# Mean layers: two destination blocks summed with dense edge-count matrices instead of gathered rows

## The chip, the core and the metric

One core of a Trainium2 chip. The metric is the device time of one execution in microseconds (us), the median over runs. A profile is one execution taken by the hardware profiler: "span" is the time from its first to its last instruction. The engines are TensorE (PE; PEld is its weight load), VectorE (DVE), ScalarE (ACT), GpSimd (POOL) and SyncE (SP); ACT, SP and POOL also issue DMAs.

## The reference

The input is x (3125 nodes x 256), and 50000 edges src, dst sorted by dst. Two layers of a graph network run one after the other; each adds a graph convolution, a linear attention and a feed-forward part to x. The change touches only the graph convolution of the first one, which itself has three mean layers:

```python
def _sage_conv(x, src, dst, Wl, bl, Wr, num_nodes):
    msg = x[src]
    agg = jax.ops.segment_sum(msg, dst, num_segments=num_nodes)
    deg = jax.ops.segment_sum(jnp.ones((src.shape[0],), x.dtype), dst, num_segments=num_nodes)
    mean = agg / jnp.maximum(deg, 1.0)[:, None]
    return jnp.einsum('nd,od->no', mean, Wl) + bl + jnp.einsum('nd,od->no', x, Wr)
...
dst = jnp.minimum((3125 * jax.random.uniform(jax.random.fold_in(_gk, 3), (50000,)) ** 2.0).astype(jnp.int32), 99999)
```

The square makes low destinations heavy. Of the 25 blocks of 125 destinations the first ones hold 10194, 4139, 3222, 2695 and 2350 edges, the last two 1056 and 975. Edges are taken in tiles of 128 and groups of four tiles, 98 groups. In the sorted list block 0 lies in groups 0 to 19, block 1 in 19 to 27, block 2 in 27 to 34 and the last block ends in group 97. A group that holds a block border is visited once for each of the two blocks.

## The kernel before

The setup loads edges and x, turns the edge lists so that an edge is a partition (idx for src, dstf for dst), finds for each block its first and last group (qrun, read by `group_range`), normalises x into h and stores it as the table tab[0] in DRAM. In SBUF, h shares its place with x1_all.

A mean layer L works on POOL, SP, PE, DVE and ACT at once. POOL runs through all 98 groups: for each it waits for a free place in the ring G (28 slots, seven groups; `s_free`), and issues four indirect DMAs (L551), each of which gathers 128 rows of tab[L] by 128 indices. SP turns each landed group into one step of `s_landed`. DVE builds for each tile a 128x125 one-hot of the destinations within the block (`one_hots`, L738). PE waits for the group and for the one-hots, and adds one-hot x gathered rows into the block's PSUM bank (`add`, L1362); the gathered rows carry a column of ones, so the last column counts edges. A matmul with zeros ends the block's sum (L1402, `s_sum`).

`layer` calls `body(b, ...)` for b = 0 to 27 and staggers the work: body b sums block b, makes the mean, transposes and weight products of block b - 1 and what follows for block b - 2 (softmax pieces in layer 0, normalisations in layer 2) and b - 3 (the router in layer 2). ACT applies ReLU into ho and stores it as a row block of tab[L + 1]; it fetches the block's own rows from tab[L] with a DMA (`own_rows`). POOL starts layer L + 1 when all 25 blocks are stored (`s_stored`). After layer 2, PE starts the feed-forward part (L1465); its gelu on ACT (L1189) writes into G and first waits until POOL has left the third layer (`s_gathers_done`). Then comes the second graph layer, whose own gathers (L571) are not changed.

The first wait of PE on a group, and what it frees:

```python
def add(b, q, first):
    pe.wait_ge(s_landed[L], q + 1)
    for u in range(U):
        pe.wait_ge(s_onehot[L], (q + b) * U + u + 1)
        m = pe.matmul(sums_of(L, b), oh[:, u, :], G[:, ring(q, u), 0:D + 1].rearrange("p a d -> p (a d)"),
                      start=first and u == 0, stop=False, skip_group_check=True)
        if u:
            m.then_inc(s_summed[L], 1)
        elif not first:

            m.then_inc(s_free[L], 1)
```

## Time and profile before

| | |
|---|---|
| median of 3 runs | 3157.11 us (3152.36 to 3158.59) |
| the profiled execution | 3150.92 us |
| its span | 3149.2 us |
| mean granted TensorE clock | 0.849 |
| busy, share of the span | PE 73%, PEld 50%, DVE 48%, ACT 11%, POOL 51% |

Busy time of PE is modelled from pipelined matmuls and is no measure of its peak. The span holds the three mean layers up to about 1720 us, and the feed-forward part and the second graph layer behind them.

### The profile page before, as it was taken

The numbers are of one execution on the slowest core, as the hardware profiler recorded it, in microseconds if no ns is written. First come the engines' busy times: TensorE is split into PE (matmuls) and PEld (weight loads), VectorE is DVE, ScalarE is ACT, GpSimd is POOL, SyncE is SP. The second block draws the span as 40 slices with busy tenths as digits, with TensorE's granted clock in tenths as the row PEclk, the third lists the DMA queues.
The fourth block names the chain that finished last, engine by engine and source line by source line (L and its number), as shares of the span: only waits on it lengthen the run. The fifth ranks groups of instructions, "written<-read, shape, count | busy, mean of one in ns | idle before, by whom it ended". The sixth has DMA issues, their size and how long they took to land.

```text
span 3149.2 us, 45454 instructions
## 1 busy us (share of the span) xinstructions
PE 2311.3 (73%) x8275; PEld 1561.1 (50%) x8276; DVE 1511.0 (48%) x4282; ACT 351.9 (11%) x832; POOL 1607.1 (51%) x1642
## 2 busy tenths in 40 slices
PE   1467899756778956787777998877666666676787
PEld 0345566534556734565554665444444444445444
DVE  6233455423334422455455924641566666662455
ACT  0000111100001100011111232321000000002222
POOL 0777777577777667777550001321777765520000
PEclk9878999978899987899888998878777777765788
DMA  4333344333344433333221001001544533310000
GB/s 145 101 108 113 118 123 126 89 105 110 117 119 125 118 98 107 112 118 116 88 85 28 7 16 30 18 13 28 127 127 126 131 99 94 95 45 2 8 16 16
DMA packets 149659, 265.24 MB, mean 84 GB/s; under 512 B 45506, under 2 KB 98801, under 8 KB 149614
## 3 DMA queue, kind: packets, MB, share of 16 engines
q0 software_dynamic: 75264, 207.23, 23.5%
q1 hardware_dynamic: 51600, 35.15, 3.9%
q10 hardware_dynamic: 22750, 22.40, 2.3%
q14 instruction: 34, 0.28, 0.0%
q8 instruction: 11, 0.18, 0.0%
HBM read 248.44 MB, written 16.23 MB: 84 GB/s over the span
## 4 chain that ended last, share of the span: by engine, by line
POOL 35%; issue 22%; PE 20%; DVE 12%; SPq 3%; DVEq 3%; DMA 2%; ACT 2%; POOLq 1%; ACTq 0%
POOL G L551 28%; POOL G L571 6%; PE PS L1362 5%; PE PS L1598 2%; PE PS L1652 2%; DVE bigv L839 1%; DVE bigv L841 1%; PE PS L1665 1%; DVE oh L992 1%; POOL bigv L559 1%; PE PS L1586 1%; SPq L461 1%; PE PS L1572 1%; PE PS L1565 1%; DVE bigx L1094 1%
## 5 line engine op out<-in xcount | busy, mean ns | idle before, releaser
L551 POOL DMA_INDIRECT G<-tab,idx x1176 | 1120.8, 953 | 527.5 <-issue 469.8
L1362 PE MATMUL PS<-G,oh 128*125 x2928 | 845.6, 442 | 413.6 <-SPq L439 339.3
L1362 PEld LDWEIGHTS PS<-G,oh 128*125 128x125 f32 x2928 | 598.4, 214 | 629.4 <-issue 535.4
L738 DVE TENSOR_SCALAR oh<-iota,boff,dstf 128x125 f32<-128x125 f32 x1464 | 444.9, 362 | 780.6 <-PE PS L1362 712.8
L571 POOL DMA_INDIRECT G<-gtab,idx x392 | 415.1, 1059 | 278.0 <-issue 114.9
L1598 PE MATMUL PS<-bigq,oh 128*125 x976 | 363.1, 535 | 107.7 <-DVE oh L992 107.7
L1598 PEld LDWEIGHTS PS<-bigq,oh 128*125 128x125 f32 x976 | 243.0, 261 | 170.0 <-issue 119.1
L559 POOL TENSOR_TENSOR bigv<-bigv 125x512 f32<-125x512 f32 x25 | 35.5, 1421 | 376.0 <-DVE bigv L896 376.0
L985 DVE TENSOR_TENSOR bigq<-G,bigq x122 | 150.2, 1231 | 28.8 <-issue 28.5
L1586 PE MATMUL PS<-tabh,bigq 125*128 (+1 forms) x488 | 70.3, 188 | 108.1 <-DVE bigq L965 105.1
L1586 PEld LDWEIGHTS PS<-tabh,bigq 125*128 (+1 forms) x488 | 46.4, 103 | 175.0 <-issue 156.6
L1141 ACT ACTIVATE rT<-PS 128x500 f32<-128x500 f32 x75 | 44.2, 589 | 466.9 <-PE PS L1372 465.5
L965 DVE TENSOR_SCALAR bigq<-bigq,dcol (+1 forms) x122 | 45.0, 369 | 101.3 <-SPq L505 55.3
L1414 PE MATMUL PS<-wA,rT 128*125 128x256 f32 x300 | 90.4, 426 | 1.8 <-ACT rT L1141 1.8
L992 DVE TENSOR_TENSOR oh<-iotab,dstf 128x250 f32 (+1 forms) x244 | 91.3, 412 | 0.6
L1465 PE MATMUL PS<-bigk,wB 128*128 (+1 forms) x224 | 87.4, 548 | 4.6 <-issue 4.4
L1473 PE MATMUL PS<-wB,G 128*125 128x256 f32 x400 | 88.2, 381 | 0.0
L1417 PE MATMUL PS<-wA,rT 128*125 128x256 f32 x300 | 85.6, 408 | 0.0
L1171 ACT ACTIVATE ho<-PS 125x256 f32<-125x256 f32 x50 | 19.2, 384 | 581.2 <-PE PS L1417 581.2
L1665 PE MATMUL PS<-wB,bigq 64*125 64x256 f32 x200 | 64.0, 472 | 27.1 <-DVE bigx L1094 21.5
L1473 PEld LDWEIGHTS PS<-wB,G 128*125 128x125 f32 x400 | 74.6, 188 | 13.1 <-issue 2.0
L1652 PE MATMUL PS<-bigk,wB 128*128 (+1 forms) x168 | 72.2, 590 | 9.4 <-ACTq L1294 9.4
(332 smaller groups left out, 2461.2 us busy)
## 6 DMA issues: line engine op xcount, KB each, us to landing
G<-tab,idx POOLq DMA_INDIRECT x1176
bigq<-drow SPq DMA_DIRECT2D x98, 125.0 KB
st<-tab ACTq DMA_DIRECT2D x75, 125.0 KB
G<-gtab,idx POOLq DMA_INDIRECT x392
tab<-ho ACTq DMA_DIRECT2D x50, 125.0 KB
bigq<-in_x_dram SPq DMA_DIRECT2D x5, 625.0 KB
tab<-bigx SPq DMA_DIRECT2D x5, 625.0 KB
xs<-in_x_dram ACTq DMA_DIRECT2D x25, 125.0 KB
```

What stands on the lines that cost most here:

```text
L551: pool.indirect_dma_start(out=G[:, t % SLOTS, 0:D], out_offset=None, in_=tab[L][:, :], in_offset=bass.IndirectOffsetOnAxis(ap=idx[:, t:t + ...
L571: pool.indirect_dma_start(out=G[:, t % SLOTS, :], out_offset=None, in_=gtab[:, :], in_offset=bass.IndirectOffsetOnAxis(ap=idx[:, t:t + 1], ...
L738: dve.tensor_scalar(oh[:, u, :], iota[:, :], boff[:, ds(b, 1)], dstf[:, ds(q % NG * U + u, 1)], ALU.add, ALU.is_equal).then_inc(s_onehot[L ...
L985: dve.tensor_tensor(w[:, :, 0:D].rearrange("p u (h f) -> p u h f", h=4), G[:, ds(q % AHEAD * U, U), 0:D].rearrange("p u (h f) -> p u h f", ...
L992: dve.tensor_tensor(oh[:, u:u + 2, :], iotab[:, ds(b % 2, 1), :].broadcast_to((128, 2, P)), dstf[:, ds(q % NG * U + u, 2)].rearrange("p (u ...
L1362: m = pe.matmul(sums_of(L, b), oh[:, u, :], G[:, ring(q, u), 0:D + 1].rearrange("p a d -> p (a d)"), start=first and u == 0, stop=False, s ...
L1414: pe.matmul(O, rT[:, 0, c * P:c * P + P], WrT[:, L, c, :], start=(c == 0), stop=False)
L1473: x = pe.matmul(B[4 + k][0:P, 0:D], hT[:, m, k * P:k * P + P], w2[:, m, :], start=False, stop=(m == HC - 1))
L1586: m = pe.matmul(PS[:, ds(4 + n % 2, 1), 24 * u:24 * u + 24].rearrange("p a h -> p (a h)"), ohT[:, ds(n % 2, 1), u * ET:u * ET + ET].rearra ...
L1598: pe.matmul(S, oh[:, u, :], wh[:, ds(n % 2 * U + u, 1), :].rearrange("p a d -> p (a d)"), start=False, stop=False, skip_group_check=True). ...
L1652: m = pe.matmul(to[:, 0:n], w, xlT[:, c, ds(g * TOK, n)], start=(c == 0), stop=(c == KC - 1))
L1665: pe.matmul(B[bank + e // 2][0:P, e % 2 * D:e % 2 * D + D], ffh[7 + e][0:64, k * P:k * P + P], eW3[0:64, e, :], start=True, stop=True)
```

## The change

For blocks 0 and 1 (ND = 2) the setup builds on chip a matrix of edge counts, 125 destinations x 3125 sources. For each tile of these blocks DVE makes a one-hot of the destinations (ohD) and one of the sources (ohS, 3126 wide, two buffers, which lie in G), both bf16; PE multiplies them in seven matmuls into seven PSUM banks. DVE reads the banks out with their row sums (the degrees), PE transposes the matrix in 25 pieces, and DVE and ACT copy the pieces to adjr (block 0) and adjs (block 1). SP keeps both in DRAM (adj), and loads the next one into adjr in five pieces as the pieces are used. In each mean layer, blocks 0 and 1 are then summed by 25 f32 matmuls of adjr with x1_all, which holds the layer's input rows: ReLU now writes there and not into ho, and `own_rows` is a copy on ACT in place of a DMA.

POOL gathers from block 2's first group (base) on, in rounds of two halves of seven groups; the number of rounds is worked out on chip, rounded up. The indices of a half are copied to idxc by POOL itself. It starts when the counting has ended (`s_count_sum`). After a layer's body PE frees seven more places. Besides, x comes and the first table goes over two DMA queues (SP and ACT), the weights of the setup are loaded behind that, and w1 and w2 of the feed-forward part, whose place adjr takes, are loaded in layer 2. Some semaphores are merged.

```diff
...
+        def relative_range(eng, b):
+
+            return [eng.value_load(qrel[0:1, k, ds(b, 1)], min_val=0, max_val=NB * NG) for k in range(2)]
+
...
-            for g in range(5):
+            for g in range(0, 5, 2):
                 sp.dma_start(xin[0:P, 5 * g:5 * g + 5, :], I["x"].rearrange("(b p) d -> p b d", p=P)[:, 5 * g:5 * g + 5, :]).then_inc(s_x[g], 16)
...
-            sp.dma_start(w1[:, :, :], I["L0_ffn_w1"].rearrange("(c p) d -> p c d", p=128)).then_inc(s_ffn_w, 16)
-            sp.dma_start(w2[:, :, :], I["L0_ffn_w2"].rearrange("(c p) d -> p c d", p=128)).then_inc(s_ffn_w, 16)
...
             sp.wait_ge(s_runs, 3)
-            turn = [0] + [sp.value_load(turns[0:1, k:k + 1], min_val=TURNS, max_val=2 * NB * TURNS) for k in range(1, 3)]
+            sp.wait_ge(s_adjT_dve, 4)
+            sp.wait_ge(s_adjT_act, 3)
+            sp.dma_start(adj[0].rearrange("p (c n) -> p c n", c=NB), adjr).then_inc(s_adj_kept, 16)
+            sp.wait_ge(s_adjT_dve, 7)
+            sp.wait_ge(s_adjT_act, 7)
+            sp.dma_start(adj[1].rearrange("p (c n) -> p c n", c=NB), adjs).then_inc(s_adj_kept, 16)
+            sp.wait_ge(s_adj_kept, 32)
+            rounds = sp.value_load(turns[0:1, 4:5], min_val=2, max_val=NB * TURNS)
             for L in LAYERS:
-                with sp.Fori(turn[L % 2], turn[L % 2 + 1]) as k:
+                for o in range(L * ND, L * ND + ND):
+                    if o:
+                        for k in range(PIECES):
+                            sp.wait_ge(s_adj_used, (o - 1) * PIECES + k + 1)
+                            sp.dma_start(adjr[:, 5 * k:5 * k + 5, :], adj[o % ND].rearrange("p (c n) -> p c n", c=NB)[:, 5 * k:5 * k + 5, :]).then_inc(s_adj_in[k], 16)
+                with sp.Fori(0, rounds) as k:
                     for t in range(AHEAD):
-                        sp.wait_ge(s_slots[L // 2][t], k * 64 + 64)
+                        if L == 1:
+                            sp.wait_ge(s_slots[0][t], rounds * 64 + (k * 64 + 64))
+                        else:
+                            sp.wait_ge(s_slots[L // 2][t], k * 64 + 64)
                         sp.sem_inc(s_landed[L], 1)
...
-            pool.wait_ge(s_runs, 3)
+            pool.wait_ge(s_runs, 5)
+
+            pool.wait_ge(s_count_sum, ND)
+            pool.memset(G[:, :, D:GR], 1.0).then_inc(s_consts, 1)
+            base = pool.value_load(qrun[0:1, 0, ND:ND + 1], min_val=0, max_val=NB * NG)
+            rounds = pool.value_load(turns[0:1, 3:4], min_val=1, max_val=NB * TURNS)
             for L in LAYERS:
                 if L == 0:
                     pool.wait_ge(s_table0, 5 * 16)
                 else:
                     pool.wait_ge(s_stored, L * NB * 16)
-                groups = pool.value_load(turns[0:1, 0:1], min_val=NG, max_val=NB * NG)
-                with pool.Fori(0, groups, NG) as q:
-                    for g in range(NG):
-                        pool.wait_ge(s_free[L], q + (g + 1))
-                        pool.sem_inc(s_taken, 1)
-                        for u in range(U):
-                            t = g * U + u
-                            pool.indirect_dma_start(out=G[:, t % SLOTS, 0:D], out_offset=None, in_=tab[L][:, :],
-                                                    in_offset=bass.IndirectOffsetOnAxis(ap=idx[:, t:t + 1], axis=0)).then_inc(s_slots[L // 2][g % AHEAD], 16)
-                pool.wait_ge(s_landed[L], groups)
+
+                def indices(half, j):
+                    pool.tensor_copy(idxc[:, half, :], idx[:, ds((base + j) % NG * U, SLOTS)]).then_inc(s_idx, 1)
+                indices(0, 0)
+                with pool.Fori(0, rounds) as k:
+                    for half in range(2):
+                        pool.wait_ge(s_idx, rounds * (2 * L) + (k * 2 + (L + half + 1)))
+                        for g in range(AHEAD):
+                            j = k * (2 * AHEAD) + (half * AHEAD + g)
+                            pool.wait_ge(s_free[L], j + 1)
+                            pool.sem_inc(s_taken, 1)
+                            if g == AHEAD - 1:
+
+                                indices(1 - half, j + 1)
+                            for u in range(U):
+                                t = g * U + u
+                                pool.indirect_dma_start(out=G[:, t, 0:D], out_offset=None, in_=tab[L][:, :],
+                                                        in_offset=bass.IndirectOffsetOnAxis(ap=idxc[:, half, t:t + 1], axis=0)).then_inc(s_slots[L // 2][g], 16)
+                pool.wait_ge(s_idx, rounds * (2 * L + 2) + (L + 1))
+                pool.wait_ge(s_landed[L], rounds * (2 * AHEAD))
                 pool.sem_inc(s_gathers_done, 1)
...
+            dve.tensor_tensor(tf[:, 13:14], qs[:, NB - 1:NB], qg[:, ND - 1:ND], ALU.subtract).then_inc(s_runs_step, 1)
+            dve.wait_ge(s_runs_step, 16)
+            dve.tensor_scalar(tr[:, 0:1], tf[:, 13:14], 2 * AHEAD - 0.5, 1.0 / (2 * AHEAD), ALU.add, ALU.mult).then_inc(s_runs_step, 1)
             dve.wait_ge(s_runs_step, 17)
+            dve.tensor_copy(tri, tr[:, 0:1]).then_inc(s_runs_step, 1)
+            dve.wait_ge(s_runs_step, 18)
+            dve.tensor_copy(tr[:, 1:2], tri).then_inc(s_runs_step, 1)
+            dve.wait_ge(s_runs_step, 19)
+            dve.tensor_tensor(tr[:, 2:3], tr[:, 1:2], tr[:, 0:1], ALU.is_gt).then_inc(s_runs_step, 1)
+            dve.wait_ge(s_runs_step, 20)
+            dve.tensor_tensor(tf[:, 3:4], tr[:, 1:2], tr[:, 2:3], ALU.subtract).then_inc(s_runs_step, 1)
+            dve.wait_ge(s_runs_step, 21)
+            dve.tensor_scalar(tf[:, 4:5], tf[:, 3:4], 2.0, None, ALU.mult).then_inc(s_runs_step, 1)
...
+            dve.wait_ge(s_iota, 13)
+            dve.wait_ge(s_row_kept, 16)
+            for b in range(ND):
+
+                def src_one_hots(q):
+                    for u in range(U):
+                        t = ds(q % NG * U + u, 1)
+
+                        dve.wait_ge(s_counted, (q + b) * U + (u + 1))
+                        dve.tensor_scalar(ohD[:, u, :], iota[:, :], boff[:, b:b + 1], dstf[:, t], ALU.add, ALU.is_equal).then_inc(s_src_onehot, 1)
+                        dve.tensor_scalar(ohS[u % 2], siota, srcf[:, t], None, ALU.is_equal).then_inc(s_src_onehot, 1)
+                q0, q1 = group_range(dve, b)
+                with dve.Fori(q0, q1) as q:
+                    src_one_hots(q)
+                dve.wait_ge(s_count_sum, b + 1)
+                for k in range(7):
+                    n = min(512, N - 512 * k)
+                    dve.tensor_scalar(counts[b][:, 512 * k:512 * k + n], B[k][0:P, 0:n], 0.0, 0.0, ALU.add, ALU.add, accum_out=degd[:, b, k:k + 1]).then_inc(s_count_out, 1)
...
+            for i in range(0, 7 * ND, 2):
+                b, k = divmod(i, 7)
+                n = min(4, NB - 4 * k)
+                dve.wait_ge(s_turned, 16 + i + 1)
+                dve.tensor_copy((adjr, adjs)[b][:, 4 * k:4 * k + n, :], B[i % 8][0:P, 0:n * P].rearrange("p (c n) -> p c n", c=n)).then_inc(s_adjT_dve, 1)
...
-                        dve.wait_ge(s_summed[L], (q + b) * (U - 1) + max(u, 1))
-                        dve.tensor_scalar(oh[:, u, :], iota[:, :], boff[:, ds(b, 1)], dstf[:, ds(q % NG * U + u, 1)], ALU.add, ALU.is_equal).then_inc(s_onehot[L], 1)
...
                     dve.wait_ge(s_sum, g + 1)
+                    if isinstance(b, int) and b < ND:
+                        dve.sem_inc(s_mean, 2)
+                        dve.tensor_scalar(st[0:P, 1, :], S[:, 0:D], degd[:, b, 8:9], None, ALU.mult).then_inc(s_mean, 1)
+                        return
...
+            for g in range(1, 5, 2):
+                act.dma_start(xin[0:P, 5 * g:5 * g + 5, :], I["x"].rearrange("(b p) d -> p b d", p=P)[:, 5 * g:5 * g + 5, :]).then_inc(s_x[g], 16)
...
+            for g in range(1, 5, 2):
+                act.wait_ge(s_normed, 5 * g + 5)
+                act.dma_start(tabb[0][:, 5 * g:5 * g + 5, :], h[0:P, 5 * g:5 * g + 5, :]).then_inc(s_table0, 16)
+            for i in range(1, 7 * ND, 2):
+                b, k = divmod(i, 7)
+                n = min(4, NB - 4 * k)
+                act.wait_ge(s_turned, 16 + i + 1)
+                act.activation((adjr, adjs)[b][:, 4 * k:4 * k + n, :], B[i % 8][0:P, 0:n * P].rearrange("p (c n) -> p c n", c=n), ACT.Copy).then_inc(s_adjT_act, 1)
...
-                def own_rows(t):
-                    act.wait_ge(s_ownT, L * NB + t + 1)
-                    act.dma_start(st[0:P, 0, :], tab[L][ds(t * P, P), :]).then_inc(s_own_in, 16)
-
                 def x_rows(t):
                     act.wait_ge(s_ln1, t * 12 + 1)
                     act.dma_start(xs[:, :], I["x"][ds(t * P, P), :]).then_inc(s_x_rows, 16)
+
+                def own_rows(t):
+                    act.activation(st[0:P, 0, :], blk(x1_all, t), ACT.Copy).then_inc(s_own_in, 1)
 
...
                         if sums:
                             own_rows(t + 1)
+                        if L == 2 and isinstance(b, int) and b == ND:
+                            act.wait_ge(s_adj_used, 3 * ND * PIECES)
+                            act.dma_start(w1[:, :, :], I["L0_ffn_w1"].rearrange("(c p) d -> p c d", p=128)).then_inc(s_ffn_w, 16)
+                            act.dma_start(w2[:, :, :], I["L0_ffn_w2"].rearrange("(c p) d -> p c d", p=128)).then_inc(s_ffn_w, 16)
...
                         if L < 2:
                             act.wait_ge(s_rows, L * NB + t + 1)
-                            if L or not isinstance(b, int) or b > 1:
-                                act.wait_ge(s_stored, (L * NB + t) * 16)
-                            act.activation(ho[0:P, :], psO[0:P, 0:D], ACT.Relu).then_inc(s_relu, 1)
+                            act.activation(blk(x1_all, t), psO[0:P, 0:D], ACT.Relu).then_inc(s_relu, 1)
                             act.wait_ge(s_relu, L * NB + t + 2)
-                            act.dma_start(tab[L + 1][ds(t * P, P), :], ho[0:P, :]).then_inc(s_stored, 16)
+                            act.dma_start(tab[L + 1][ds(t * P, P), :], blk(x1_all, t)).then_inc(s_stored, 16)
...
+            pe.sem_inc(s_counted, 2)
+            pe.wait_ge(s_runs, 5)
+            pe.wait_ge(s_edgeT_out, 8)
+            for b in range(ND):
+
+                def count(q, first):
+                    for u in range(U):
+                        pe.wait_ge(s_src_onehot, ((q + b) * U + (u + 1)) * 2)
+                        for k in range(7):
+                            n = min(512, N - 512 * k)
+                            m = pe.matmul(B[k][0:P, 0:n], ohD[:, u, :], ohS[u % 2][:, 512 * k:512 * k + n], start=first and u == 0, stop=False, skip_group_check=True)
+                        m.then_inc(s_counted, 1)
+                q0, q1 = group_range(pe, b)
+                if b:
+                    pe.wait_ge(s_count_out, 7 * b)
+                count(q0, True)
+                with pe.If(q1 > q0 + 1):
+                    with pe.Fori(q0 + 1, q1) as q:
+                        count(q, False)
+                for k in range(7):
+                    n = min(512, N - 512 * k)
+                    m = pe.matmul(B[k][0:P, 0:n], zrow[:, 0:P], zrow[:, 0:n], start=False, stop=True, skip_group_check=True)
+                m.then_inc(s_count_sum, 1)
+            pe.wait_ge(s_count_out, 7 * ND)
+            for i in range(7 * ND):
+                b, k = divmod(i, 7)
+                if i >= 8:
+                    pe.wait_ge((s_adjT_dve, s_adjT_act)[i % 2], (i - 8) // 2 + 1)
+                for c in range(4 * k, min(NB, 4 * k + 4)):
+                    m = pe.transpose(B[i % 8][0:P, (c - 4 * k) * P:(c - 4 * k) * P + P], counts[b][:, c * P:c * P + P], ident[0:P, 0:P])
+                m.then_inc(s_turned, 1)
+            pe.wait_ge(s_adjT_dve, 7)
+            pe.wait_ge(s_adjT_act, 7)
...
                 def body(b, sums, rows_, after, later):
+                    gathered = sums and not (isinstance(b, int) and b < ND)
                     if sums:
-                        q0, q1 = group_range(pe, b)
 
                         pe.wait_ge(s_mean, (L * NB + b) * 3 + 1)
+                    if gathered:
+                        q0, q1 = relative_range(pe, b)
                         add(b, q0, True)
+                    elif sums:
+                        S = PS[0:P, (L * NB + b) % 2, 0:D]
+                        for c in range(NB):
+                            k, i = divmod(c, NB // PIECES)
+                            if i == 0 and L * ND + b:
+                                pe.wait_ge(s_adj_in[k], (L * ND + b) * 16)
+                            if L and b == 0 and c in (0, NB - 1):
+                                pe.wait_ge(s_relu, L * NB + (c > 0))
+                            m = pe.matmul(S, adjr[:, c, :], x1_all[:, c, :], start=(c == 0), stop=(c == NB - 1))
+                            if i == NB // PIECES - 1:
+                                m.then_inc(s_adj_used, 1)
...
-                    if sums:
+                    if gathered:
                         with pe.If(q1 > q0 + 1):
                             with pe.Fori(q0 + 1, q1) as q:
                                 add(b, q, False)
+                    if sums:
                         pe.matmul(sums_of(L, b), zrow[:, 0:P], zrow[:, 0:D + 1], start=False, stop=True, skip_group_check=True).then_inc(s_sum, 1)
...
                 layer(pe, body)
-                swept = pe.value_load(turns[0:1, 4:5], min_val=0, max_val=1)
-                for k in range(NB - AHEAD):
-                    pe.wait_ge(s_landed[L], swept * ((NB - 1) * (NG - 1) + k + 1) + NG)
+                for k in range(AHEAD):
+                    pe.wait_ge(s_landed[L], pe.value_load(turns[0:1, 6 + k:7 + k], min_val=1, max_val=NB * NG))
                     pe.sem_inc(s_free[L], 1)
...
```

## Rows read from the trace of the kernel before

**Rows 1.** The page: chain by engine; groups: busy, mean ns | idle before

```profile
POOL 35%; issue 22%; PE 20%; DVE 12%; SPq 3%; DVEq 3%; DMA 2%; ACT 2%; POOLq 1%; ACTq 0%
...
L551 POOL DMA_INDIRECT G<-tab,idx x1176 | 1120.8, 953 | 527.5 <-issue 469.8
L1362 PE MATMUL PS<-G,oh 128*125 x2928 | 845.6, 442 | 413.6 <-SPq L439 339.3
```

**Rows 2.** Timeline of POOL, layer borders: start us, us, engine, line, operation, idle before

```profile
84.76 1.16 POOL L551 DMA_INDIRECT G<-tab,idx  x1 [79.57 <-issue]
...
576.66 0.94 POOL L551 DMA_INDIRECT G<-tab,idx  x1 [0.30 <-issue]
601.35 0.94 POOL L551 DMA_INDIRECT G<-tab,idx  x1 [23.75 <-issue]
...
1092.47 0.95 POOL L551 DMA_INDIRECT G<-tab,idx  x1 [0.30 <-issue]
1110.58 0.94 POOL L551 DMA_INDIRECT G<-tab,idx  x1 [17.17 <-issue]
...
1643.65 1.00 POOL L551 DMA_INDIRECT G<-tab,idx  x1 [7.13 <-PE PS L1362]
```

**Rows 3.** Timeline of PE: the closes of blocks 1 and 24, three layers

```profile
229.17 0.32 PE L1402 MATMUL PS<-zrow 1*125 1x257 bf16 x1
...
587.79 0.32 PE L1402 MATMUL PS<-zrow 1*125 1x257 bf16 x1
...
745.31 0.32 PE L1402 MATMUL PS<-zrow 1*125 1x257 bf16 x1
...
1098.69 0.32 PE L1402 MATMUL PS<-zrow 1*125 1x257 bf16 x1
...
1256.29 0.47 PE L1402 MATMUL PS<-zrow 1*125 1x257 bf16 x1
...
1697.12 0.32 PE L1402 MATMUL PS<-zrow 1*125 1x257 bf16 x1
```

**Rows 4.** Timeline of DVE: the last normalisation and the first one-hots

```profile
48.45 1.70 DVE L668 TENSOR_SCALAR bigx<-bigq,mv 125x256 f32<-125x256 f32 x5
...
67.23 1.11 DVE L738 TENSOR_SCALAR oh<-iota,boff,dstf 128x125 f32<-128x125 f32 x4 [3.14 <-issue]
```

**Rows 5.** DVE instructions by line (ns: min/median/max), and one of the timeline

```profile
L965 DVE TENSOR_SCALAR bigq<-bigq,dcol x122: 352/354/530, 2194.4 to 2832.9; - x121, 125x512 bf16<-125x512 f16 x1
...
L738 DVE TENSOR_SCALAR oh<-iota,boff,dstf x1464: 324/345/583, 67.2 to 1695.4; 128x125 f32<-128x125 f32 x183
...
1725.65 3.34 DVE L841 TENSOR_SCALAR_CACHE_REDUCE bigv<-bigv,wcol 125x3000 f32<-125x3000 f32 x1
```

**Rows 6.** Timeline of PE: two streams of f32 matmuls, and cold transposes

```profile
1741.52 14.08 PE L1473 MATMUL PS<-wB,G 128*125 128x256 f32 x64
1755.43 13.58 PE L1465 MATMUL PS<-bigk,wB 128*128 x32
...
43.11 1.97 PE L1327 MATMUL PS<-ident,bigv 128*128 128x128 f32 x8 [30.39 <-DMA bl<-in_L_gnn_b3l_dram]
```

**Rows 7.** DMA issues: count, KB each, median us to landing

```profile
wA<-in_L_mix_w_dram SPq DMA_DIRECT2D x2, 256.0 KB, 3.6
```

**Rows 8.** Timeline: first FFN matmul, first gelu, VectorE's wait for the FFN

```profile
1724.18 15.49 PE L1465 MATMUL PS<-bigk,wB 128*128 x32 [4.38 <-issue]
...
1727.91 0.68 ACT L1189 ACTIVATE G<-PS,b1c 128x500 f32<-128x500 f32 x1 [6.41 <-PE PS L1465]
...
1912.42 1.29 DVE L853 COPY wA<-PS 128x512 f32<-128x512 f32 x2 [85.21 <-PE PS L1485]
```

**Rows 9.** Windows: length, busy us by engine, PEclk, DMA share, GB/s

```profile
84.70:229.00 144.30, 80.69 (x237) 55.04 (x237) 37.77 (x117) 0.59 (x1) 109.41 (x115) 0.81 0.36 105
229.00:588.00 359.00, 318.14 (x1253) 225.12 (x1251) 174.78 (x578) 46.99 (x115) 264.33 (x277) 0.94 0.40 118
...
1728.00:1912.00 184.00, 183.10 (x676) 122.95 (x675) 98.29 (x198) 51.43 (x87) 0.00 (x0) 1.00 0.07 14
```

More of the change, by code:

```diff
@@ L27 @@
 HALF = N // 2
+ND = 2
+SW = N + 1
+PIECES = 5
 EPS = 1e-5
@@ L258, in build @@
         s_sum = sem("s_sum")
+        s_idx = sem("s_idx")
+        s_src_onehot = sem("s_src_onehot")
+        s_counted = sem("s_counted")
+        s_count_sum = sem("s_count_sum")
+        s_count_out = sem("s_count_out")
+        s_adjT_dve = sem("s_adjT_dve")
+        s_adjT_act = sem("s_adjT_act")
+        s_adj_kept = sem("s_adj_kept")
+        s_adj_in = [sem(f"s_adj_in{k}") for k in range(PIECES)]
+        s_adj_used = sem("s_adj_used")
         s_mean = sem("s_mean")
@@ L656, in _ @@
+            dve.tensor_scalar(qs, qs, since, 0.0, ALU.subtract, ALU.max).then_inc(s_runs_step, 1)
+            dve.wait_ge(s_runs_step, 28)
+            dve.tensor_copy(qrel[:, 0, 1:NB + 1], qg).then_inc(s_runs, 1)
+            dve.tensor_copy(qrel[:, 1, 0:NB], qs).then_inc(s_runs, 1)
+            dve.tensor_scalar(siota, bigv[:, 0:SW].bitcast(I32), -HALF, None, ALU.add).then_inc(s_iota, 1)
             for g in range(5):
@@ L796, in follow_q @@
                     n = b * 6 + 1
+                    if isinstance(b, int) and b == 0:
+                        dve.wait_ge(s_adj_kept, 32)
                     dve.wait_ge(s_q_exp, b + 1)
@@ L815, in body @@
                         follow(b - 2)
-                    if sums:
+                    if gathered:
                         with dve.If(q1 > q0 + 1):
@@ L1397, in body @@
                         m.then_inc(s_router, 1)
-                    if sums:
+                    if gathered:
                         with pe.If(q1 > q0 + 1):
```

151 lines of the change are left out of this document (92 added, 59 removed).

## The prediction

> **What bounds the kernel now.** I read the page first: its chain and its costliest groups [rows 1]. The chain goes more through POOL than through anything else, and nearly all of that is L551, the indirect gathers of the three mean layers (392 a layer). TensorE's own largest group, L1362, sat idle 413.6 us, 339.3 of them until SyncE reported a group as landed: the sums wait for the gathers. Then the timeline of POOL alone [rows 2]: in layer 0 gathers start from 84.76 to 576.66, 392 with no stall, so 1.255 us each and 5.02 us for a group of four. Layer 1 runs at the same pace (601.35 to 1092.47). Between layers POOL stands for 24 and 17 us, until the last rows are stored. Only late in layer 2 does POOL wait for TensorE (the row at 1643.65) [rows 2].
>
> The third view is the matmul that closes a block's sum (L1402), one a block [rows 3]. It cuts each layer into "blocks 0 and 1" and "blocks 2 to 24". From block 1's close to block 24's: 358.6, 353.4 and 440.8 us. From block 24's close to block 1's close of the next layer: 157.5 and 157.6 us, of which 28 groups x 5.02 = 140 are gathers. Block 1 of layer 0 closes at 229.2, 144.4 after the first gather. For 71 groups POOL needs 356 us, so layers 0 and 1 are bound by gathers; layer 2's 440.8 is far longer than that: there the row work behind each sum sets the pace, and POOL waits.
>
> **What the change takes out.** Blocks 0 and 1 hold groups 0 to 27, block 2 starts in group 27 (the edge counts in the section on the reference give this). So 71 of 98 groups are still needed. But the gather loop runs in rounds of 14: floor((71 + 13.5) / 14) = 6 rounds, 84 groups. Thirteen groups a layer, 65 us of POOL, fetch rows that nobody sums, and POOL leaves a layer only when they have landed. The last seven are not even released until TensorE has finished the layer's body.
>
> **Term 1, building the counts (before layer 0).** POOL now starts only after the counting, since the one-hots lie in G. Normalising ended at 50.2 [rows 4]; the x loads now come over two queues, VectorE has some 7 us of small operations more in front, so I take 49 for the start. Blocks 0 and 1 visit 20 + 9 groups, 116 tiles. Per tile VectorE makes a 128x125 one-hot, 0.28 at its pace of four in 1.11 [rows 4], and a 128x3126 one (f16 in, bf16 out, compared with one scalar a partition). L965 is that form: 0.354 for 512 [rows 5]. Against L738 (0.345 for 125 f32) I read some 0.22 as fixed, the rest as 0.26 ns an element, so 3126 cost 1.03. Bounds: below, all of L965's rate spread over 3126 without overhead, 0.81; above, L841's rate, 3.34 for 3000 [rows 5], 3.5. I take 1.03, since L965 is the same operation with the same types.
>
> TensorE runs seven bf16 matmuls a tile, 3125 columns. An f32 call shows as two records (2928 for 1464 one-hots, [rows 1, 5]), 500 columns at 0.424 a record in a stream [rows 6]; a bf16 call shows as one. If the one record takes one pass where the f32 record takes two, 512 columns cost 0.215 and a tile 1.4; if it costs what the f32 record costs, 2.7. I take 1.4. The 3126-wide one-hots are two deep, so two tiles need at least VectorE 1.3 + TensorE 1.4 and the tail of its last matmul, 0.2: 2.9, or 1.45 each; with hand-overs and address arithmetic I take 1.6 (between 1.3, VectorE alone, and 2.0): 116 x 1.6 = 186. Around it: the first tile 1.5, the two closes 3, and seven banks read out between the blocks, 7 x (0.22 + up to 0.53) = 5. Counting ends at 49 + 186 + 10 = 245.
>
> Then, in series: block 1's banks 5, degrees 1, 14 banks of four transposes at 1.97 cold [rows 6] and about half of that warm, 18; six weight transposes and the bias pieces, which before filled the 17 us between 50.2 and the first one-hots at 67.2 [rows 4]; dense block 0 and block 1, each 25 f32 calls = 50 records of 256 columns at 0.22 [rows 6], 11 warm, 13 with a cold start. 245 + 5 + 1 + 18 + 17 + 13 + 12 = 311; the loads of block 1's matrix run piece by piece behind block 0 (a 256 KB load lands in 3.6 us, [rows 7]), 1 more: 312. Term 1: 312 - 229.2 = **+83**.
>
> **Term 2, blocks 2 to 24 of layers 0 and 1.** When block 1 closes, POOL has seven groups (35 us) in G. The first slot is freed some 9 us later, then 64 groups at 5.02 = 321, close 4: 334; in layer 0, where the row work nearly keeps POOL's pace (its last close came 10 us after its last gather, against 5 in layer 1, [rows 2, 3]), I take 337. The new loop copies 28 indices on POOL every seven groups; no row shows it. Below it is nothing, above what a gather takes, 1.25 us; it moves far less than a gather prepares, so I take 0.4, 12 copies, 5 a layer. 342 - 358.6 = **-17** and 339 - 353.4 = **-15**.
>
> **Term 3, the two borders.** Last needed sum closes; POOL still issues 13 groups (the 71st issue ended some 5 us before): gone at +60, landed +62. SyncE is inside its landing loop until then, so the matrix for the next block 0 is requested only at +62.5, though nothing else holds it. First piece +66, dense blocks 15 and 11 us behind: +92. 92 - 157.5 = **-65.5**, 92 - 157.6 = **-65.6**. POOL restarts at +63 and has its seven groups when the dense blocks are done, so the gathers start no later for it.
>
> **Term 4, blocks 2 to 24 of layer 2.** Bound by row work, in the early blocks by both: **0**. ScalarE now copies own rows (0.4 us) in front of the qT and xlT copies on which TensorE waits: at most 23 x 0.3 = +7; gathers ready earlier: at most -15.
>
> **Term 5, the end of layer 2.** The gelu writes G and waits for all gathers. Before: block 24 closes at 1697.1, first FFN matmul 1724.2, first gelu 1727.9, +31 [rows 8]. Now the last seven groups leave after the layer's body, whose end lies before that first matmul (+27; I take +22): 35 us, landed +60, gelu +62. TensorE has four banks to fill meanwhile, which the wait swallows: **+30**. VectorE sat 85 us until the FFN's matmuls were done [rows 8], so this delay passes on whole. ReLU straight into x1_all, own rows without a DMA, w1 and w2 loaded in layer 2: hidden behind the gathers or by row work, priced at nothing; without that cover 0.4 us a block.
>
> Sum: 83 - 17 - 15 - 65.5 - 65.6 + 0 + 30 = -50. The profiled execution took 3150.9 (span 3149.2); the median of three is 3157.1, 6.2 above it. 3157 - 50 = **3107**.
>
> **Rivals.**
> (a) TensorE needs 2.7 us a tile, at 1.2 GHz or because a bf16 record costs an f32 one: with overhead 2.75, 116 x 1.15 = +133, 3240, slower. For it: in the first gathers, TensorE 56% busy, the clock was 0.81 [rows 9]. Against: where it was 89% busy 0.94, and in the FFN 1.00, 2.4 GHz [rows 9]; in the counting it would be busy some 85%. Chance 0.08. The Trainium skill (TensorE: Matmul & The Clock Gate, "A second HAM failure mode: psum-queue depth-cycling") tells of a kernel of 512-wide bf16 matmuls cycling through PSUM banks whose short idle gaps made the clock swing between its two levels, which the seven banks here resemble; by it the time would be between 3107 and 3240. The trace has no bf16 stream that shows it.
> (b) The wide one-hot runs at half L965's rate: 1.85 instead of 1.03, a tile about 2.15: +64, 3171, slower. The change loses from 2.0 us a tile upward (50 / 116 = 0.43 over 1.6). Chance 0.10.
> (c) The gathers slow down in the new loop: 0.1 us more in each of layers 0 and 1, 672 x 0.1 = +67, 3174; at half of it no change. For it: indices now come from a buffer that POOL itself writes. Against: L551's 0.95 is one operation whatever its index. Chance 0.10.
> (d) It saves more: VectorE alone sets the counting (1.3: -35), layer 2 runs ahead on ready gathers (-15), the loads at a border cost 3 less each: 3050. Chance 0.19.
> (e) The forecast, 3075 to 3145 around 3107: 0.53.
>
> Range: (e) and (d) and the near halves of (b) and (c), 3040 to 3185; outside it lie (a), the far ends of (b) and (c), some of (d). Times within 0.2% (3151 to 3163) are about what three runs of this kernel cannot tell from no change (they spread 6 us). Faster: (e) nearly whole, (d), the small ends of (c): 0.73; same 0.06; slower 0.21.
>
> **What would show it.** Right: 1008 gathers at 1.25 us; first gather near 247; closes of dense block 1 near 312, 745 and 1176; POOL gathering 13 groups after each block 24; gelu some 62 after layer 2's block 24. Wrong, in order of money: the time of a tile in the counting (1.6), then the borders (92), then POOL's pace.

## Result and the profile after

The changed kernel takes 3109.5 us (median of four runs, 3101.1 to 3116.3) against 3155.1 of the kernel before beside it: a ratio of 0.985, with a 95% interval of 0.983 to 0.988. Forecast were 3107, within 3040 to 3185. The profiled execution took 3116.3 us (span 3114.6), the slowest of the four; the profiled one of the kernel before (3150.9) lies below all four of its times. So the two traces differ by 34.6 us where the medians differ by 45.7.

The closing matmuls of the sums answer to [rows 3]: after the change they are L1582, and those of blocks 0 and 1 of layer 0, of block 24, and of block 1 and block 24 of the next layers stand here (PE timeline: start, duration, engine, line, operation).

```profile
282.58 0.32 PE L1582 MATMUL PS<-zrow 1*125 1x257 bf16 x1
303.22 0.32 PE L1582 MATMUL PS<-zrow 1*125 1x257 bf16 x1
645.30 0.32 PE L1582 MATMUL PS<-zrow 1*125 1x257 bf16 x1
742.45 0.32 PE L1582 MATMUL PS<-zrow 1*125 1x257 bf16 x1
1078.49 0.32 PE L1582 MATMUL PS<-zrow 1*125 1x257 bf16 x1
1180.49 0.32 PE L1582 MATMUL PS<-zrow 1*125 1x257 bf16 x1
1615.09 0.32 PE L1582 MATMUL PS<-zrow 1*125 1x257 bf16 x1
```

Set against [rows 3] (and, for the gelu, [rows 8]) they give the terms of the sum one by one:

| stretch | before | after | measured | forecast |
|---|---|---|---|---|
| start to dense block 1, layer 0 | 229.2 | 303.2 | +74.0 | +83 |
| blocks 2 to 24, layer 0 | 358.6 | 342.1 | -16.5 | -17 |
| border 0 to 1 | 157.5 | 97.2 | -60.4 | -65.5 |
| blocks 2 to 24, layer 1 | 353.4 | 336.0 | -17.3 | -15 |
| border 1 to 2 | 157.6 | 102.0 | -55.6 | -65.6 |
| blocks 2 to 24, layer 2 | 440.8 | 434.6 | -6.2 | 0 |
| block 24 to the first gelu | 30.8 | 61.1 | +30.3 | +30 |
| first gelu to the end | 1421.3 | 1438.4 | +17.1 | 0 |
| sum | | | -34.6 | -50 |

So the total was met partly by luck: a term that was taken too dear (the first) stands against two that were taken too cheap (the borders). In this pair of traces, 17 us also came up where nothing was changed.

**The counting.** Its closing matmuls (L1474), the first gather behind them, the first gather behind POOL's first seven groups, and three windows of the counting (columns: stretch, its length, busy time and instructions of each engine, granted clock, DMA share, GB/s):

```profile
178.23 1.53 PE L1474 MATMUL PS<-zrow 1*125 1x512 bf16 x7
241.40 1.53 PE L1474 MATMUL PS<-zrow 1*125 1x512 bf16 x7
245.87 1.17 POOL L598 DMA_INDIRECT G<-tab,idxc  x1 [1.02 <-issue]
312.37 0.95 POOL L598 DMA_INDIRECT G<-tab,idxc  x1 [30.91 <-PE PS L1527]
60.00:178.00 118.00, 111.96 (x541) 67.22 (x539) 98.39 (x153) 0.00 (x0) 0.00 (x0) 1.00 0.11 35
178.00:187.00 9.00, 3.82 (x15) 2.09 (x14) 6.29 (x18) 0.00 (x0) 0.00 (x0) 0.68 0.00 0
187.00:241.00 54.00, 51.47 (x246) 30.81 (x245) 43.87 (x68) 0.00 (x0) 0.00 (x0) 0.99 0.00 0
```

The first one-hot starts at 52.4, so block 0's 80 tiles took (178.2 - 52.4) / 80 = 1.57 us each, and the first gather comes at 245.9 where 247 was forecast. TensorE was busy 95% and its granted clock was 1.00 and 0.99, the upper of its two levels (2.4 GHz), in both blocks' streams (it was 0.68 in the 9 us between them, while VectorE read the banks out). What spoke against this, the kernel whose clock swings while it cycles through PSUM banks (the Trainium skill, TensorE: Matmul & The Clock Gate, "A second HAM failure mode: psum-queue depth-cycling"), did not show here: seven banks in turn, and the clock stayed up from tile to tile.

Two tiles of the stream (timeline of DVE and PE):

```profile
119.05 1.03 DVE L762 TENSOR_SCALAR G<-G 128x3126 bf16<-128x3126 f16 x1
120.14 2.89 PE L1463 MATMUL PS<-G 128*125 128x512 bf16 x14 [0.15 <-DVE G L762]
120.41 1.03 DVE L762 TENSOR_SCALAR G<-G 128x3126 bf16<-128x3126 f16 x1
121.89 0.35 DVE L761 TENSOR_SCALAR G<-iota,boff,dstf 128x125 bf16<-128x125 f32 x1 [0.46 <-PE PS L1463]
```

The 3126-wide one-hot takes 1.03 us, the number worked out from L965 [rows 5]. Each engine waits for the other by turns: TensorE 0.15 for a one-hot, VectorE 0.46 for a buffer.

**The border and the end.** The timeline around block 24's close of layer 0 (645.30), on SyncE's queue, POOL and TensorE, and then the end of layer 2:

```profile
703.88 0.20 POOL L584 COPY idxc<-idx 128x28 int32 x1 [2.03 <-SPq L472]
703.94 20.95 SPq L465 DMA_DIRECT2D wB<-adj  x10
708.51 9.29 PE L1557 MATMUL PS<-bigx,wB 125*125 125x256 f32 x30 [36.33 <-issue]
718.64 2.42 PE L1557 MATMUL PS<-bigx,wB 125*125 125x256 f32 x10 [0.85 <-DMA wB<-adj]
722.18 2.42 PE L1557 MATMUL PS<-bigx,wB 125*125 125x256 f32 x10 [1.12 <-DMA wB<-adj]
749.93 1.00 POOL L598 DMA_INDIRECT G<-tab,idxc  x1 [9.97 <-PE PS L1527]
...
1637.89 0.95 POOL L598 DMA_INDIRECT G<-tab,idxc  x1 [14.99 <-PEq L1632]
1674.93 1.28 ACT L1320 ACT_TABLE_LOAD   x1 [36.96 <-POOLq L602]
1676.22 2.38 ACT L1320 ACTIVATE G<-PS,b1c 128x500 f32<-128x500 f32 x4
```

SyncE asks for the matrix 58.6 us behind the close, when the last of the 13 surplus groups has landed, and POOL starts the next layer at the same moment. TensorE's first dense matmul follows 63.2 behind the close. Then a piece of the matrix (305 KB) is there every 3.5 us, of which its ten records take 2.4: the loads set the pace of the two dense blocks, 34 us, and POOL, with seven groups in G, stands 9.97 us. In layer 2 the last seven groups start only at 1637.9, and the gelu comes 61.1 behind block 24's close.

### The profile page after: what moved, and what is told of

Same layout as the page of the kernel before. It is cut to its first block, busy times and chain, and to the rows that moved or that the text cites. A ratio compares the mean times of both kernels' runs of the same rounds, so it can differ in the third digit from the quotient of the medians.

```text
span 3114.6 us, 44810 instructions
## 1 busy us (share of the span) xinstructions
PE 2340.2 (75%) x8755; PEld 1573.2 (51%) x8756; DVE 1559.6 (50%) x4212; ACT 373.8 (12%) x914; POOL 1469.8 (47%) x1514
## 4 chain that ended last, share of the span: by engine, by line
PE 19%; issue 14%; DVE 12%; POOL 9%; DVEq 4%; DMA 2%; ACT 2%; SPq 2%; POOLq 0%; ACTq 0%
POOL G L619 6%; PE PS L1527 4%; PE PS L1777 3%; PE PS L1831 2%; POOL G L598 2%; DVE bigv L959 1%; DVE oh L1112 1%; DVE bigv L961 1%; PE PS L1844 1%; POOL bigv L607 1%; PE PS L1765 1%; DMA wB<-adj 1%; PE PS L1751 1%; SPq L494 1%; PE PS L1744 1%
## 5 line engine op out<-in xcount | busy, mean ns | idle before, releaser
L598 POOL DMA_INDIRECT G<-tab,idxc x1008 | 964.5, 957 | 429.1 <-issue 283.8
L1527 PE MATMUL PS<-G,oh 128*125 x2232 | 593.2, 416 | 162.7 <-SPq L472 86.6
L1527 PEld LDWEIGHTS PS<-G,oh 128*125 128x125 f32 x2232 | 429.0, 201 | 296.3 <-issue 235.5
L851 DVE TENSOR_SCALAR oh<-iota,boff,dstf 128x125 f32<-128x125 f32 x1116 | 328.9, 359 | 429.5 <-PE PS L1527 362.7
L1463 PE MATMUL PS<-G 128*125 128x512 bf16 (+1 forms) x812 | 172.5, 363 | 49.2 <-DVE G L762 48.2
L1463 PEld LDWEIGHTS PS<-G 128*125 128x125 bf16 x812 | 103.1, 138 | 118.8 <-DVE G L762 66.5
L1557 PE MATMUL PS<-bigx,wB 125*125 125x256 f32 x300 | 78.0, 419 | 103.3 <-DMA wB<-adj 57.4
L762 DVE TENSOR_SCALAR G<-G 128x3126 bf16<-128x3126 f16 x116 | 119.5, 1030 | 0.0
L1644 PE MATMUL PS<-bigk,wB 128*128 (+1 forms) x224 | 90.4, 562 | 31.1 <-ACT G L1320 26.3
L1594 PE MATMUL PS<-wA,rT 128*125 128x256 f32 x300 | 91.6, 431 | 3.0 <-ACT rT L1270 3.0
```

The costliest lines, as they stand in the source:

```text
L598: pool.indirect_dma_start(out=G[:, t, 0:D], out_offset=None, in_=tab[L][:, :], in_offset=bass.IndirectOffsetOnAxis(ap=idxc[:, half, t:t + ...
L762: dve.tensor_scalar(ohS[u % 2], siota, srcf[:, t], None, ALU.is_equal).then_inc(s_src_onehot, 1)
L851: dve.tensor_scalar(oh[:, u, :], iota[:, :], boff[:, ds(b, 1)], dstf[:, ds((q + base) % NG * U + u, 1)], ALU.add, ALU.is_equal).then_inc(s ...
L1463: m = pe.matmul(B[k][0:P, 0:n], ohD[:, u, :], ohS[u % 2][:, 512 * k:512 * k + n], start=first and u == 0, stop=False, skip_group_check=True)
L1557: m = pe.matmul(S, adjr[:, c, :], x1_all[:, c, :], start=(c == 0), stop=(c == NB - 1))
L1594: pe.matmul(O, rT[:, 0, c * P:c * P + P], WrT[:, L, c, :], start=(c == 0), stop=False)
```

## Experiments

Theory S: what POOL gathers beyond the need sets the borders and layer 2's end. Rival D: the dense blocks and the loads of their matrix set them.

**e1: 71 groups.** The rounds become five, and one group behind them; the release behind a layer's body goes.

```
+NEED = 71
+FULL, REST = divmod(NEED, 2 * AHEAD)
...
-                with pool.Fori(0, rounds) as k:
+                with pool.Fori(0, FULL) as k:
...
+                for c in range(REST):
...
-                for k in range(AHEAD):
-                    pe.wait_ge(s_landed[L], pe.value_load(turns[0:1, 6 + k:7 + k], ...))
-                    pe.sem_inc(s_free[L], 1)
```

> Only the 71 groups that blocks 2 to 24 need are gathered in each layer (the number stands in the kernel as a constant, so it fits this edge list alone), and nothing is released behind a layer's body. Theory S (the 13 surplus groups set the borders and the end): at block 24's close everything asked for has landed, SyncE asks for the next matrix before the close, POOL starts again when the last rows are stored, about +12. From block 24's close to dense block 1's close 97 and 102 become about 42 each; from layer 2's block 24 to the first gelu 61 becomes 31. Saved 55 + 60 + 30 = 145: about 2964 us. Rival D (the two dense blocks and the loads of their matrix set the border, the surplus runs beside them): only POOL's stops of 11 and 12 and the 30 at the end can go, 3109 - 53 = 3056; if the end too is set elsewhere, 3086.

Measured: 2960.8 us, ratio 0.940 (0.938 to 0.943). Block 24's closes of layers 0 and 1, dense block 1's behind them, POOL's first gather of layer 1, and layer 2's end:

```profile
644.22 0.32 PE L1596 MATMUL PS<-zrow 1*125 1x257 bf16 x1
657.52 0.98 POOL L593 DMA_INDIRECT G<-tab,idxc  x1 [0.93 <-POOL idxc L588]
687.97 0.32 PE L1596 MATMUL PS<-zrow 1*125 1x257 bf16 x1
1024.26 0.32 PE L1596 MATMUL PS<-zrow 1*125 1x257 bf16 x1
1063.87 0.32 PE L1596 MATMUL PS<-zrow 1*125 1x257 bf16 x1
1499.40 0.32 PE L1596 MATMUL PS<-zrow 1*125 1x257 bf16 x1
1526.45 0.68 ACT L1334 ACTIVATE G<-PS,b1c 128x500 f32<-128x500 f32 x1 [2.89 <-PE PS L1654]
```

The borders are 43.8 and 39.6, POOL starts 13.3 behind the close, the gelu 27 behind it. Rival D falls: the surplus, not the dense blocks, set both places, and it cost the change some 145 us (142 by the two ratios, 149 by the medians).

**e2: the matrix asked for early.** The pieces of the next layer's first matrix are requested ahead of the landing loop.

```
-                for o in range(L * ND, L * ND + ND):
+                for o in range(L * ND + 1, min((L + 1) * ND + 1, 3 * ND)):
```

> SyncE asks for the next layer's first matrix before its landing loop instead of behind it; the 13 surplus groups stay. Theory S: TensorE has both dense blocks done some 42 us behind block 24's close instead of 97, but POOL is still busy until +59 and its first group lands at +66, so only POOL's stops (11 and 12 us, in which it has seven groups and waits for the dense blocks) go: about 3088 us. Rival D (the dense blocks and their loads set the border): both borders fall to about 42, 3109 - 115 = 2994 us.

Measured: 3083.5 us, ratio 0.979 (0.976 to 0.982).

```profile
646.44 0.32 PE L1582 MATMUL PS<-zrow 1*125 1x257 bf16 x1
684.78 0.32 PE L1582 MATMUL PS<-zrow 1*125 1x257 bf16 x1
726.05 0.32 PE L1582 MATMUL PS<-zrow 1*125 1x257 bf16 x1
701.13 0.94 POOL L598 DMA_INDIRECT G<-tab,idxc  x1 [0.30 <-issue]
705.23 0.97 POOL L598 DMA_INDIRECT G<-tab,idxc  x1 [0.94 <-POOL idxc L584]
```

Dense block 0 closes 38.3 behind block 24 instead of 79.2, dense block 1 only 79.6 instead of 97.2: the edit brings the first matrix forward alone, and SyncE asks for the second, as before, when the surplus has landed (704.1). So "both done some 42 us behind" was not reached, and rival D is not put to the full test here; e1 excludes it. What e2 shows is that POOL does not start sooner (705.23; 705.03 in the changed kernel), since at 701 it is in its surplus either way, and that its stops go (749.93 above). That is what theory S said.

**e3: one dense block, rounds of 14 kept.** ND = 1; the matrix stays in SBUF, and its stores, loads and waits are taken out.

```
-ND = 2
+ND = 1
...
-            sp.dma_start(adj[0].rearrange("p (c n) -> p c n", c=NB), adjr).then_inc(s_adj_kept, 16)
...
-            sp.dma_start(adj[1].rearrange("p (c n) -> p c n", c=NB), adjs).then_inc(s_adj_kept, 16)
...
-                for o in range(L * ND, L * ND + ND):
...
```

> Only block 0 is summed by a matrix; it stays in SBUF and is never loaded again. 79 groups are needed, and the loop of rounds of 14 still gathers 84. Theory S (what POOL gathers counts, not what is needed): counting has 36 tiles less (57 us) and one readout, first gather near 180 instead of 246; POOL's stop of 31 us behind its first seven groups shrinks to about 5, the stops at the borders go; only five surplus groups, so no wait of the gelu for late groups. About 3109 - 121 = 2988 us. Rival P (the second dense block pays for itself, as the change has it: 8 groups of 5.02 us a layer in layers 0 and 1 against 66 us of counting, with layer 2 at 18 us a block either way): 3109 + 80 - 66 = 3123, and up to 3160 if layer 2 loses 40 too.

Measured: 2982.1 us, ratio 0.948 (0.945 to 0.951).

```profile
182.66 1.17 POOL L586 DMA_INDIRECT G<-tab,idxc  x1 [1.02 <-issue]
217.29 0.95 POOL L586 DMA_INDIRECT G<-tab,idxc  x1 [0.30 <-issue]
220.55 0.95 POOL L586 DMA_INDIRECT G<-tab,idxc  x1 [2.32 <-PE PS L1513]
```

Gathers start 63 us sooner, POOL's stop behind its first seven groups is 2.3 us where it was 30.9, and POOL gathers 84 groups a layer as with two blocks. In the change as made the second dense block thus costs some 120 us: its 8 groups a layer were never saved, since 71 and 79 round up to the same 84. (In the traces, 23 us of the difference lie behind the first gelu, in code that is the same; see e9.)

**e4: narrow one-hots.**

```
-dve.tensor_scalar(ohS[u % 2], siota, srcf[:, t], None, ALU.is_equal)
+dve.tensor_scalar(ohS[u % 2][:, 0:512], siota[:, 0:512], srcf[:, t], None, ALU.is_equal)
```

> VectorE writes only 512 of the 3126 columns of each wide one-hot, the rest is zero from the start, so the counts of most sources are left out; TensorE's seven matmuls a tile stay. The tile of 1.57 us then shows TensorE's own pace. If both engines share it by turns over the two buffers (the step in the prediction: (1.3 + 1.4 + 0.2) / 2 = 1.45 and hand-overs): about 1.45, counting 14 us shorter. If VectorE alone sets the tile: well below 1.45. If TensorE alone sets it: 1.57 as before.

Measured: 3083.7 us, one execution. (The kernel leaves out most counts, so only its counting is read here.) The window of block 0's counting:

```profile
60.00:168.00 108.00, 108.00 (x553) 69.72 (x552) 47.37 (x156) 0.00 (x0) 0.00 (x0) 1.00 0.12 39
```

TensorE is busy all the time; block 0's 80 tiles take 56.6 to 168.5, 1.40 each, and counting ends 15.7 sooner. So the term's 1.4 for seven one-pass matmuls was right, and 0.17 a tile is the hand-over across two buffers.

**e5: both e1 and e2.** The two diffs together.

> Both edits of the two runs before together: 71 groups gathered in each layer (a constant that fits this edge list alone), and the next matrix asked for ahead of SyncE's landing loop. Theory S: without surplus groups the landing loop ends before block 24's close, so the request was never late, and POOL, which starts 13 us behind the close and fills its seven places by 48, is not held up by dense blocks that end at 44: 2955 to 2962 us, as with 71 groups alone (2961). Rival D (dense blocks and loads still on the path): dense block 1 closes up to 20 us earlier at each border, and 2 x 20 go: 2921.

Measured: 2956.9 us, ratio 0.940 (0.937 to 0.942): inside the forecast of S, nothing of D's 40. With exact counts the request was never late.

**e6: one dense block with its 79 groups.** e3 with NEED = 79 as in e1.

> One dense block and only the 79 groups that blocks 1 to 24 then need (again a constant). Theory S: against one block with 84 groups (2982) POOL starts 13 behind block 24's close instead of 19, at two borders, and the gelu waited for nothing there either: about 2970, so that with exact counts the second dense block is worth some 10 us. Rival (the second block pays nothing): below 2961.

Measured: 2957.6 us, ratio 0.940 (0.938 to 0.941): 3 us below the 2961 of e1 that was named as the bound, which is less than the two intervals can tell apart. So over the whole kernel no gain of the second block is shown. Up to the FFN's last matmul it does pay: e1 reaches it at 1708.8, e6 at 1722.7. Behind it e1 takes 1252.6 us and e6 1233.2, in the same code. That is the 17 us of the table again, and e9, e10 and e12 look at it.

**e7: four wide one-hots, 71 groups.**

```
-        ohS = [flat[:, 1564 * k:1564 * k + SW // 2].bitcast(BF16) for k in (1, 2)]
+        ohS = [bigq[:, 1564 * k:1564 * k + SW // 2].bitcast(BF16) for k in range(U)]
...
-            pe.sem_inc(s_counted, 2)
+            pe.sem_inc(s_counted, U)
```

> As with 71 groups (2961), and the wide one-hots lie in four buffers (in the place of x, free by then) instead of two, so VectorE can be four tiles ahead. If the hand-over over two buffers costs the difference between 1.57 us a tile and TensorE's own 1.40 (from the run with narrow one-hots): 116 x 0.15 = 17 less, about 2944. If TensorE's pace with full one-hots is slower for another reason (both engines at memory at once): 2961.

Measured: 2942.3 us, ratio 0.934 (0.932 to 0.936), 18.5 below e1.

```profile
164.70 1.53 PE L1489 MATMUL PS<-zrow 1*125 1x512 bf16 x7
```

The first one-hot starts at 53.5, so a tile is 1.39 now ((164.7 - 53.5) / 80). The hand-over was the buffers, not both engines at memory.

**e8: e7, the bias pieces moved, block 1 of layer 0 read where it was evicted.**

```
+                for k in ((0, 1), (2,))[b]:
+                    bias_part(k)
                 dve.wait_ge(s_count_sum, b + 1)
...
-                            m = pe.matmul(S, adjr[:, c, :], x1_all[:, c, :], ...)
+                            m = pe.matmul(S, (adjs if L == 0 and b else adjr)[:, c, :], x1_all[:, c, :], ...)
```

> 71 groups, four wide one-hots, the three bias pieces (9.6 us of small VectorE operations for which TensorE waits ahead of dense block 0) moved behind the last one-hots of the two counted blocks, and dense block 1 of layer 0 read from the SBUF copy that its evictions wrote instead of being stored and loaded (TensorE waits 7 us for that load). If each wait ends last in its place: 2961 - 17 - 9 - 7 = 2928. If POOL, which has seven groups ready at 280 and stands still until dense block 1 is done, were the limit in layer 0: 2961.

Measured: 2927.4 us, ratio 0.930 (0.929 to 0.932).

```profile
264.28 0.32 PE L1602 MATMUL PS<-zrow 1*125 1x257 bf16 x1
273.43 0.94 POOL L593 DMA_INDIRECT G<-tab,idxc  x1 [12.62 <-PE PS L1547]
```

Dense block 1 closes 38.9 sooner than in the changed kernel (303.2), of which counting gives 19.5. POOL still stands 12.6 us with its seven groups (30.9 in the changed kernel), so in layer 0 TensorE's path, not POOL's, sets block 2's start.

**e9 and e10: the changed kernel and the kernel before once more.** No edit.

> The changed kernel once more, unaltered, for its trace: up to the last matmul of the FFN it should repeat within 2 us (1857.6). Behind that the first trace took 1257.0 us against 1238.9 of the kernel before, in instructions that the change does not touch. If this is the spread of single executions (the clock falls at other places of the same stream), the repeat differs from 1257 by some 5 to 15 us; if the changed kernel is slower there for a cause of its own, it repeats within 3.

> The kernel before once more, unaltered, for its trace. FFN's last matmul at 1910.3 again within 2 us; behind it 1238.9 if that part is bound to the kernel, anything from 1233 to 1257 (the lowest and highest of the traces so far) if it is the spread of single executions.

Measured: 3111.0 and 3158.9 us. The FFN's last matmul came at 1860.6 and 1914.9, 3.0 and 4.6 later than in the first traces; from there to the end 1248.6 (1257.0 in the first trace) and 1242.2 (1238.9). Behind the FFN the second pair thus differs by 6.4 where the first differed by 18.1, so some 12 us of that are the spread of single executions. (With the first gelu at 1680.85 and 1732.54, the last row of the table becomes +3.8, the sum -47.9, and every other row stays within 2.5.) What is left is bound to the kernel: the eight traces of kernels with two dense blocks until here took 1246.8 to 1257.0, the five others (before twice, e3, e6, e11) 1232.1 to 1242.2.

**e11: e6 with four wide one-hots and the bias pieces moved.** The edits of e7 and e8 on e6.

> One dense block, the 79 groups that it needs (a constant), four wide one-hots and the bias pieces moved; nothing is stored or loaded again. Against one block with 79 groups (2958): 80 tiles x 0.15 = 12 and the bias pieces 9.6, about 2936. Against the same with two blocks (2927): the second block, with counting at 1.4 us a tile, is then worth about 9 us. Rival: POOL, whose seven groups are ready some 35 us behind the counting, takes back what the dense block gains: 2945 or more.

Measured: 2946.9 us, ratio 0.934 (0.933 to 0.936), 11 above the forecast, on the rival's side but not by its mechanism: POOL had no stop behind its first seven groups, and layer 1 closed 16.7 sooner than in e6. Layer 2 gave 9.6 of it back (block 1 to block 24: 451.2 against 441.6), where the row work sets the pace; that stretch took 429.0 to 451.2 over all traces. With cheap counting the second block is worth 13 us by the ratios of e8 and e11, 19.5 by their medians.

**e12: e8 with the tiles behind one small tile 32 bytes lower.**

```
-        degd = sb("degd", [P, ND, 9])
+        degd = sb("degd", [P, ND, 8])
...
-            dve.reciprocal(degd[:, :, 8:9], degd[:, :, 7:8])
+            dve.reciprocal(degd[:, :, 7:8], degd[:, :, 7:8])
```

> The kernel of the run with everything (2927) with one edit: the reciprocal of the degrees is written over the degrees, so that this small tile takes 64 bytes a partition instead of 72 (96 in steps of 32), and all tiles behind it in SBUF lie 32 bytes lower, where they lie in the kernels with one dense block. Behind the FFN's last matmul the ten traces of kernels with two blocks took 1247 to 1257 us, the others 1232 to 1242, and POOL's first product a block there (512 elements, the same operands) takes 1.47 us in the one and 1.42 in the other. Theory A (where the tiles lie in SBUF): 1.42 again and 1233 behind the FFN, about 2911 us. Theory I (something else that two blocks bring, such as where the instructions lie): 1.47 and 1249 again, 2927.

(Eight traces, not ten as that text has it.) Measured: 2921.2 us, ratio 0.927 (0.925 to 0.929), the lowest median here. The 6 below e8 are no support for theory A: POOL's product took 1.47 again and the part behind the FFN 1249.1. Theory A falls. POOL's first product a block, in the kernel before, the changed one and e12:

```profile
L559 POOL TENSOR_TENSOR bigv<-bigv 125x512 f32<-125x512 f32 x25 | 35.5, 1421 | 376.0 <-DVE bigv L896 376.0
L607 POOL TENSOR_TENSOR bigv<-bigv 125x512 f32<-125x512 f32 x25 | 36.8, 1472 | 306.1 <-DVE bigv L1016 306.1
L621 POOL TENSOR_TENSOR bigv<-bigv 125x512 f32<-125x512 f32 x25 | 36.8, 1470 | 374.0 <-DVE bigv L1036 374.0
```

## Why the prediction was right, step by step

**Term 1 (+83, measured +74).** The tile was 1.57 for 1.6, its parts (VectorE 0.26 + 1.03, TensorE 1.4, two buffers) each as worked out, and counting ended at 242.9 for 245 although it began 3.4 late. What was mis-sized is the transposes, at 18. The row of 1.97 [rows 6] was read as one bank of four; its eight records are eight transposes, two banks (here 50 transposes show as 50 records), so the price was twice too high. All 50 took 8.6 us: 28 at 0.21 each while the granted clock was at its lower level (1.2 GHz), then 22 at 0.11 at the upper (its mean here is 0.65). The other way, dense block 1 closed 20.6 behind block 0 (282.58, 303.22) where 13 had been taken, since TensorE waited 7 us for its matrix: SyncE asked for it at 285.1, when its two stores had landed. In e8, which needs no load there, the two closes lie 11.7 apart.

```profile
246.91 8.60 PE L1482 MATMUL PS<-ident,bigk 125*125 125x125 f32 x50 [3.98 <-DVE bigk L769]
246.90:255.50 8.60, 8.59 (x50) 8.41 (x50) 4.24 (x10) 3.44 (x6) 6.46 (x8) 0.65 0.36 108
289.84 13.02 PE L1557 MATMUL PS<-bigx,wB 125*125 125x256 f32 x50 [6.95 <-DMA wB<-adj]
```

Rivals (a) and (b) fall with this (clock 1.00 and the one-hot at 1.03).

**Term 2 (-17, -15; measured -16.5, -17.3).** Right. Only the copies were taken too dear: a copy of 28 indices takes 0.22 us, but most of it falls into the 0.30 that POOL leaves between two gathers anyway. The gather behind a copy starts 1.33 after the one ahead of it, 0.08 more than without, so 12 copies cost 1 us a layer and not 5. A gather is issued every 1.25 us as before, so rival (c) falls.

**Term 3 (-65.5, -65.6; measured -60.4, -55.6).** The mechanism is the one forecast, and e1 shows it: without the 13 groups the borders shrink from 97 and 102 to 44 and 40. Two sizes were off. The two dense blocks were taken as TensorE's 15 + 11 with the loads hidden but for a first piece; they took 34, one piece each 3.5 us, loads and gathers at work together (in layer 0, where POOL stood, TensorE took block 1's five pieces in 13.0 without a further stop: 289.84 above). And the sentence that POOL has its seven groups when the dense blocks are done hid a stop: 35 us of gathers against dense blocks that end 39 and 40 us after POOL's restart, and the first freed place some 7 later. POOL stood 10 and 11 us. e2 takes these stops away and gains 21 by the ratios, 26 by the medians.

**Term 4 (0, bounds -15 to +7; measured -6).** Inside the bounds. The repeats (446.9 before, 438.5 after) give -8; runs ahead on ready gathers are the likely reason, which no run here isolates.

**Term 5 (+30; measured +30).** Right within a microsecond up to the FFN's last matmul, 213.2 behind block 24's close in the kernel before and 242.5 in the changed one; e1 takes it back.

**What the sum lacked** is the part behind the FFN, +17 to 18 in the first pair of traces. Windows of two stretches of it, which begin 190.4 and 1010.4 us behind the FFN's last matmul (the second runs to the end), first of the kernel before, then of the changed one:

```profile
2100.70:2187.70 87.00, 79.37 (x231) 44.49 (x232) 14.47 (x48) 17.68 (x24) 0.36 (x1) 0.85 0.04 1
2920.70:3149.20 228.50, 188.43 (x502) 97.55 (x502) 121.78 (x276) 48.88 (x78) 0.00 (x0) 0.86 0.05 14
```

```profile
2048.00:2135.00 87.00, 78.05 (x218) 43.37 (x218) 13.52 (x45) 16.94 (x22) 1.20 (x1) 0.82 0.04 1
2868.00:3114.60 246.60, 199.45 (x540) 105.92 (x538) 125.37 (x289) 53.47 (x93) 0.00 (x0) 0.83 0.04 13
```

The granted clock is 0.82 and 0.83 where it was 0.85 and 0.86, and in the same 87 us 218 matmuls were done instead of 231. The same 87 us in e1 and in e6:

```profile
1899.20:1986.20 87.00, 78.81 (x211) 43.57 (x212) 13.53 (x45) 16.94 (x22) 0.43 (x1) 0.79 0.04 1
1913.10:2000.10 87.00, 79.30 (x231) 44.18 (x232) 14.53 (x48) 17.68 (x24) 0.27 (x1) 0.85 0.04 1
```

This holds over all traces: the five without a second dense block have 0.85 there, the nine with one 0.79 to 0.84. Some two thirds of the 18 us are spread all the same (e9, e10). Why kernels with two dense blocks have the lower clock there stays open; where their tiles lie in SBUF is not it (e12: the shift by 32 bytes puts them where the kernels with one block have them), and where their instructions lie wasn't tried.
